# ELU stage of a graph layer: the order of work over pairs of edge groups

**Trace summary.** One profiled execution on the slowest core, in us unless ns is written; L12 is line 12 of the kernel. 1 busy time (PEld: TensorE's weight loads), 2 busy tenths in 40 slices (PEclk: granted clock), 3 DMA queues, 4 the chain that ended last, 5 costly groups with the idle time before them and its releaser, 6 DMA issues.

```text
span 2300.8 us, 55994 instructions
## 1 busy us (share of the span) xinstructions
PE 2137.6 (93%) x14141; PEld 1563.3 (68%) x14141; DVE 1923.2 (84%) x3707; ACT 1260.7 (55%) x1934; POOL 1595.6 (69%) x1647
## 2 busy tenths in 40 slices
PE   5799999999999999999999999999996799999996
PEld 4567666767666676667666666667664688888883
DVE  6779888988888888889888888889875688888886
ACT  5556555555555555556555555555542455555554
POOL 5777777777777777777777777777777455555543
PEclk9999999999999999999999999999997799999997
DMA  7555555655555565555555555555554677777741
GB/s 206 167 175 180 183 182 169 188 169 182 187 183 175 176 188 169 182 178 182 179 182 183 173 181 187 170 182 186 174 171 149 241 251 251 256 244 254 246 160 56
DMA packets 180264, 431.13 MB, mean 187 GB/s; under 512 B 38666, under 2 KB 67978, under 8 KB 180023
## 3 DMA queue, kind: packets, MB, share of 16 engines
q1 hardware_dynamic: 132664, 336.44, 43.0%
q0 software_dynamic: 44512, 91.15, 15.2%
q10 hardware_dynamic: 2848, 0.92, 0.2%
HBM read 318.71 MB, written 109.66 MB: 186 GB/s over the span
## 4 chain that ended last, share of the span: by engine, by line
POOL 56%; PE 21%; issue 19%; DMA 2%; DVE 1%; ACT 1%; DVEq 0%; POOLq 0%; SPq 0%; ACTq 0%
POOL edge_buf L698 56%; PE ps L934 8%; PE ps L923 8%; PE ps L944 2%; DMA edge_buf<-p_table,src_idx 2%; PE ps L998 1%; PE ps L999 0%; DVE edge_buf L1210 0%; PE ps L871 0%; ACT edge_buf L1195 0%; DMA w_all<-in_L_gnn_w 0%; ACT edge_buf L1197 0%; PE ps L887 0%; PE ps L886 0%; PE ps L851 0%
## 5 line engine op out<-in xcount | busy, mean ns | idle before, releaser
L698 POOL DMA_INDIRECT edge_buf<-p_table,src_idx x1391 | 1322.4, 951 | 434.2 <-issue 418.8
L1065 ACT ACTIVATE edge_buf<-ps,vecs 128x512 f32<-128x512 f32 x391 | 268.8, 688 | 721.4 <-PE ps L871 678.8
L1281 DVE TENSOR_SCALAR node_hot_a<-ps,node_id 128x512 fp32r<-128x512 f32 x571 | 406.4, 744 | 54.1 <-PE ps L887 52.8
L1281 DVE TENSOR_SCALAR node_hot_c<-ps,node_id 128x512 fp32r<-128x512 f32 x566 | 402.8, 744 | 49.8 <-PE ps L887 46.1
L851 PE MATMUL ps<-edge_buf,wT 128*128 128x512 f32 x708 | 396.1, 642 | 2.8 <-ACT edge_buf L1065 2.7
L871 PEld LDWEIGHTS ps<-ident,edge_buf 128*128 128x128 f32 x1401 | 171.1, 144 | 312.6 <-DMA edge_buf<-p_table,src_idx 186.9
L733 POOL TENSOR_SCALAR edge_buf<-edge_buf,bn_k 128x1024 f32<-128x1024 f32 x196 | 234.1, 1195 | 206.9 <-PE ps L923 193.6
L1147 ACT ACTIVATE edge_buf<-ps,minus_one 128x1024 f32<-128x1024 f32 x196 | 217.9, 1112 | 190.9 <-PE ps L923 190.9
L871 PE MATMUL ps<-ident,edge_buf 128*128 128x128 f32 x1401 | 221.4, 281 | 94.0 <-DMA edge_buf<-p_table,src_idx 93.4
L1281 DVE TENSOR_SCALAR node_hot_b<-ps,node_id 128x512 fp32r<-128x512 f32 x380 | 273.8, 744 | 37.9 <-PE ps L887 37.9
L1269 DVE BATCH_NORM_STATS2 stats<-edge_buf 128x6 f32<-128x512 f32 x384 | 262.6, 684 | 26.7 <-ACT edge_buf L1065 26.7
(11 more groups left out here) (125 smaller groups left out, 2937.5 us busy)
## 6 DMA issues: line engine op xcount, KB each, us to landing
edge_buf<-in_edge_attr SPq DMA_DIRECT2D x130, 768.0 KB
z_edges<-edge_buf SPq DMA_DIRECT2D x130, 768.0 KB
edge_buf<-z_edges SPq DMA_DIRECT2D x130, 768.0 KB, 4.3
win_rows<-p_table SPq DMA_DIRECT2D x1920, 0.5 KB
edge_buf<-p_table,src_idx POOLq DMA_INDIRECT x1391
edge_buf<-p_table ACTq DMA_DIRECT2D x1280, 0.5 KB
w_all<-in_src SPq DMA_DIRECT2D x37, 256.0 KB
p_table<-x_sb SPq DMA_DIRECT2D x7, 448.0 KB, 2.7
```

Of the source, the lines that this page charges most:

```text
L698: pool.indirect_dma_start(out=g_buf[0:rows, r % U, k * C:(k + 1) * C], out_offset=None, in_=p_dram[:, :], in_offset=bass.IndirectOffsetOnA ...
L1065: act.activation(z_buf[:, n % EB, 0:edges], bank[:, 0:edges], ACT.Identity, bias=vecs[:, 5:6]).then_inc(saved, 1)
L1281: dve.tensor_scalar(node_hot[order % RING], src_bank[j % 2], node_id[:, a:a + 1], None, ALU.is_equal).then_inc(node_hot_dve, 1)
```

**Old kernel.**

| what | value |
|---|---|
| time, median of 3 | 2305.76 us (2304.03 to 2305.95) |
| profiled execution | 2302.57 us |
| its span | 2300.8 us |
| mean granted TensorE clock | 0.976 |
| TensorE busy | 93% |
| VectorE busy | 84% |
| GpSimd busy | 69% |
| ScalarE busy | 55% |

**Reference program.**

```python
h = jnp.maximum(_layernorm(x, axis=-1), 0.0)
# edge part, C = 128, 6250 nodes, 200000 edges, col sorted
h = jnp.concatenate([x[row], edge_attr], axis=1)
h = h @ w1.T + b1
h = jax.nn.elu(batchnorm(h, bn1_w, bn1_b))
s = jax.ops.segment_sum(h, col, num_segments=n)
cnt = jax.ops.segment_sum(jnp.ones((h.shape[0],), h.dtype), col, num_segments=n)
agg = s / jnp.maximum(cnt, 1.0)[:, None]
out = jnp.concatenate([x, agg], axis=1) @ w2.T + b2
return jax.nn.elu(batchnorm(out, bn2_w, bn2_b))
```

**Change tried.** TensorE turns the lines of two pairs, turns the sums of two earlier pairs, and then does the window products of two pairs. ScalarE copies the sums of two pairs at once, ahead of its two exponentials. VectorE loads the bases of four groups at once, and its additions stand between the maxima and the one-hots. The results of the exponential get a buffer for every pair of a turn, the scaled lines have two buffers instead of three, and the tail is treated as a pair of the last turn.

```diff
@@ -81,7 +81,7 @@
     FULL = E // GE
     TURNS = FULL // U
     SHORT = FULL - TURNS * U
-    assert TURNS >= 3 and SHORT == EB and FULL % H == 0
+    assert TURNS >= 3 and SHORT == EB and FULL % H == 0 and PU % 2 == 0 and (SHORT // 2 + 1) % 2 == 0
     LOOPED = TURNS * U
     TAIL_ROWS = (E - FULL * GE) // K
     assert 0 < TAIL_ROWS < P and FULL * GE + TAIL_ROWS * K == E
@@ -239,8 +239,8 @@
         act_rows = t_buf[:, NPS, 0:2 * C].rearrange("p (b c) -> p b c", b=2)
         src_16 = t_buf[:, NPS, GE // 2:GE].bitcast(I16)
         zi_buf = edge_buf[:, 0:U, :]
-        f_buf = g_buf[:, 0:6, :]
-        m_buf = g_buf[:, 6:12, :]
+        f_buf = g_buf[:, 0:4, :]
+        m_buf = edge_buf[:, 2 * EB + 4:2 * EB + 4 + 2 * PU, :]
         hot_bf = sb("hot_bf", [P, NPS, K, WIN], BF16)
         hot_base = next_base()
         one_hot = sb("one_hot", [P, NPS, 2, K, HALF])
@@ -411,6 +411,15 @@
                 turn(it, U)
             turn(TURNS, SHORT)
 
+        def pairs_in(groups):
+
+            return PU if groups == U else SHORT // 2 + 1
+
+        def pair_form(it, q):
+
+            tail = isinstance(it, int) and it == TURNS and q == SHORT // 2
+            return (1, TAIL_ROWS) if tail else (2, P)
+
         def scale_tiles(eng, it, tiles, scale):
 
             eng.wait_ge(ln_ready, it + 1)
@@ -726,25 +735,25 @@
                 m = it * PU + q
                 for c in sorted({2 * q // H, (2 * q + groups - 1) // H}):
                     pool.wait_ge(z_in[c], 16 * (it + 1))
-                wait(pool, lin_turned, m - NPS + 1)
+                wait(pool, lin_turned, m - 2 + 1)
 
             def line_now(it, q, groups, cols):
-                f = q % NPS * 2
+                f = q % 2 * 2
                 pool.tensor_scalar(f_buf[:, f:f + 2, :].rearrange("p a b -> p (a b)")[:, 0:cols],
                                    zi_buf[:, 2 * q:2 * q + 2, :].rearrange("p a b -> p (a b)")[:, 0:cols],
                                    bn_k[:, 1:2], bn_k[:, 4:5], ALU.mult, ALU.add).then_inc(lin_ready, 1)
 
             def turn_c(it, groups):
-                for q in range(groups // 2):
+                pairs = pairs_in(groups)
+                for q in range(pairs):
                     after, slot = norm(it, q + 2, PU)
+                    if it == TURNS and slot >= pairs:
+                        continue
                     following = (after, slot, 2, 2 * GE)
-                    if isinstance(it, int) and it == TURNS and slot == SHORT // 2:
+                    if after == TURNS and slot == SHORT // 2:
                         following = (TURNS, slot, 1, TAIL_E)
-                    ends = isinstance(it, int) and it == TURNS and slot > SHORT // 2
-
-                    if not ends:
-                        line(*following)
-                        line_now(*following)
+                    line(*following)
+                    line_now(*following)
 
             pool.wait_ge(flag_ready, 1)
             wide = pool.value_load(flag[0:1, 0:1], min_val=0, max_val=N)
@@ -928,11 +937,11 @@
                 m = it * PU + q
                 pe.wait_ge(elu_ready, m + 1)
                 pe.wait_ge(hot_ready, m + 1)
-                wait(pe, rows_copied, m)
+                wait(pe, rows_copied, m - q % 2)
                 for k in range(K):
                     for g in range(groups):
-                        last = pe.matmul(ps[g * HALF:(g + 1) * HALF, 4, 0:C], one_hot[0:rows, q % NPS, g, k, :],
-                                         m_buf[0:rows, q % NPS * 2 + g, k * C:(k + 1) * C],
+                        last = pe.matmul(ps[g * HALF:(g + 1) * HALF, 4, q % 2 * C:(q % 2 + 1) * C], one_hot[0:rows, q % NPS, g, k, :],
+                                         m_buf[0:rows, 2 * q + g, k * C:(k + 1) * C],
                                          start=(k == 0), stop=(k == K - 1), tile_position=(0, g * HALF))
                 last.then_inc(win_ready, 1)
 
@@ -944,27 +953,26 @@
                 pe.transpose(ps[:, 6 + q % 2, 0:used], win_rows[0:used, q % 2, :], ident[0:used, 0:used]).then_inc(win_turned, 1)
 
             def turn_c(it, groups):
-                for q in range(groups // 2):
-                    turn_lines(it, q, 2, P)
-                    before, slot = norm(it, q - 2, PU)
-                    if exists(before):
-                        windows(before, slot, 2, P)
-                    before, slot = norm(it, q - 3, PU)
-                    if exists(before):
-                        turn_windows(before, slot, 2)
+                for q in range(0, pairs_in(groups), 2):
+                    turn_lines(it, q, *pair_form(it, q))
+                    turn_lines(it, q + 1, *pair_form(it, q + 1))
+                    for ago in (4, 3):
+                        before, slot = norm(it, q - ago, PU)
+                        if exists(before):
+                            turn_windows(before, slot, 2)
+                    for ago in (2, 1):
+                        before, slot = norm(it, q - ago, PU)
+                        if exists(before):
+                            windows(before, slot, 2, P)
 
             pe.wait_ge(flag_ready, 1)
             wide = pe.value_load(flag[0:1, 0:1], min_val=0, max_val=N)
             with pe.If(wide < WIN):
                 edge_turns(pe, turn_c)
-                turn_lines(TURNS, SHORT // 2, 1, TAIL_ROWS)
-                windows(TURNS, SHORT // 2 - 2, 2, P)
-                turn_windows(TURNS, SHORT // 2 - 3, 2)
                 windows(TURNS, SHORT // 2 - 1, 2, P)
-                turn_windows(TURNS, SHORT // 2 - 2, 2)
                 windows(TURNS, SHORT // 2, 1, TAIL_ROWS)
-                turn_windows(TURNS, SHORT // 2 - 1, 2)
-                turn_windows(TURNS, SHORT // 2, 1)
+                for q in range(SHORT // 2 - 3, SHORT // 2 + 1):
+                    turn_windows(TURNS, q, 2 if q < SHORT // 2 else 1)
             with pe.Else():
                 def slow_group(n, rows):
                     pe.wait_ge(slow_elu, n + 2)
@@ -1141,35 +1149,42 @@
             def exponent(it, q, groups, rows):
                 m = it * PU + q
                 act.wait_ge(lin_turned, m + 1)
-                wait(act, win_ready, m - NPS + 1)
-                f = q % NPS * 2
+                wait(act, win_ready, m - PU + 1)
+                f = 2 * q
                 b = q % 2 * 2
                 act.activation(m_buf[0:rows, f:f + groups, :], ps[0:rows, b:b + groups, :], ACT.Exp,
                                bias=minus_one[0:rows, 0:1]).then_inc(exp_ready, 1)
 
-            def copy_rows(it, q, groups):
+            def copy_rows(it, q):
+
                 m = it * PU + q
-                used = groups * HALF
+                act.wait_ge(win_ready, m + 2)
+                wait(act, win_turned, m)
+                act.activation(win_rows[:, :, :].rearrange("p b c -> p (b c)"), ps[:, 4, 0:2 * C], ACT.Copy).then_inc(rows_copied, 2)
+
+            def copy_last_rows():
+
+                m = TURNS * PU + SHORT // 2
                 act.wait_ge(win_ready, m + 1)
-                wait(act, win_turned, m - 2 + 1)
-                act.activation(win_rows[0:used, q % 2, :], ps[0:used, 4, 0:C], ACT.Copy).then_inc(rows_copied, 1)
+                act.wait_ge(win_turned, m - 1)
+                act.activation(win_rows[:, 0, :], ps[:, 4, 0:C], ACT.Copy).then_inc(rows_copied, 1)
+                act.activation(win_rows[0:HALF, 1, :], ps[0:HALF, 4, C:2 * C], ACT.Copy).then_inc(rows_copied, 1)
 
             def turn_c(it, groups):
-                for q in range(groups // 2):
-                    exponent(it, q, 2, P)
-                    before, slot = norm(it, q - 2, PU)
+                for q in range(0, pairs_in(groups), 2):
+                    before, slot = norm(it, q - 4, PU)
                     if exists(before):
-                        copy_rows(before, slot, 2)
+                        copy_rows(before, slot)
+                    exponent(it, q, *pair_form(it, q))
+                    exponent(it, q + 1, *pair_form(it, q + 1))
 
             act.wait_ge(flag_ready, 1)
             wide = act.value_load(flag[0:1, 0:1], min_val=0, max_val=N)
             act.wait_ge(bn1_ready, 1)
             with act.If(wide < WIN):
                 edge_turns(act, turn_c)
-                exponent(TURNS, SHORT // 2, 1, TAIL_ROWS)
-                copy_rows(TURNS, SHORT // 2 - 2, 2)
-                copy_rows(TURNS, SHORT // 2 - 1, 2)
-                copy_rows(TURNS, SHORT // 2, 1)
+                copy_rows(TURNS, SHORT // 2 - 3)
+                copy_last_rows()
             with act.Else():
                 def slow_group(n, rows):
                     act.wait_ge(slow_in, 16 * (n + 1))
@@ -1383,9 +1398,15 @@
                 hot(one_hot[0:rows, q % NPS, 0:groups, :, 0:WIN].rearrange("p g k w -> p (g k) w"),
                     count(it, 2 * q), groups, rows, iota_row).then_inc(hot_ready, 1)
 
-            def add_window(it, q, g):
+            def load_bases(it, q, groups):
+
```

(48 more changed lines are left out.)

**Effect.** Faster: a run takes 1.4% less time than it did.

The changed kernel takes 2275.7 us (median of 4, 2274.17 to 2276.45) against 2305.86 us: a ratio of 0.9864, 95% interval 0.9851 to 0.9877, some 30 us less.

A forecast was written before the change was run, and what follows sets the result against it. TensorE and VectorE were taken to share the ELU stage's pace; 2.24 us a step falls to about 2.06, set by the slower engine, and 196 steps times 0.18 us give 35 us off: 2271 us, range 2252 to 2294.

The forecast's parts named there:

- VectorE is as near the limit as TensorE: ELU stage, steady stretch: VectorE busy 1.94 of 2.24 us a step, idle 0.30; TensorE and VectorE share the pace.
- A pause of 0.17 us per step goes from TensorE: ELU stage, TensorE's weight loads: one of two tiling-change pauses per step goes, 2.24 us becoming 2.07 and somewhat less.
- the other part of the 2.24 us: ELU stage: part of today's 2.24 us step is TensorE waiting for VectorE; no size given.
- Four bases take about 1.2 us and stick out by 0.2: VectorE, ELU stage: four base loads beside maxima of 1.22 us may stick out 0.2 us once in two steps; 2.04 a step.
- The straight line to four: Four base loads put at about 1.2 us, between one base at about 0.6 us and ScalarE's eight rows at 2.13 us.
- The tighter handshake lies inside the sum: ELU stage: tighter handshake over two bank pairs, counted with the loop's jumps within about 2.06 us a step; no separate size.
- The way to slower: four loads one behind another: VectorE's four loads at 0.6 us each, 2.4 against 1.2 hidden: 2.55 us a step, near 2365 us; slower 0.07.
- 35 us in all: ELU stage: 196 steps times 0.18 us saved take 35 us off the path.

**Why the prediction was right.**

The main cause of the 30 us: VectorE set the pace, and in each step it stood idle while it loaded its second base; with that idle time gone, TensorE could in turn use a step with fewer changes of tiling. In 300 us of the kernel before, VectorE was idle for 40.6 us, and 36.4 of them stood ahead of an addition:

```profile
DVE agg L1392 <- issue: 36.4, 134, 0.4
```

Loading four bases at once, with the order of all engines as before, gave 2286.3 us, 20 us of the 30. That edit takes fewer loads (98 load instructions against 391), takes them beside the maxima and leaves out the tests of the values' bounds (no assertion on their line against 391); how the 20 us divide among the three was not tried. The regrouping on TensorE gave the rest, but only together with VectorE's new order: with the regrouping and the four bases at once, but VectorE's old order, the kernel took 2302.5 us, no different from before.

- **VectorE is as near the limit as TensorE.** Right. Of 2.24 us a step it was idle for 0.30; after, a step is 2.03 us with 1.94 busy. With the loads changed alone, VectorE waits for ScalarE, which it did not in this stretch before, and a step takes 2.16 us, which TensorE's weight loads and pauses fill (252.87 and 47.2 of 300 us), so before the change VectorE was the slower of the two. The chain of waits of before named only TensorE: no wait of TensorE for VectorE's maxima is listed there, and what was lost per turning was small (8.5 us in 46 cases ahead of it, put down to "issue").
- **A pause of 0.17 us per step goes from TensorE.** Right in kind, sized too large. With the products of one pair put back between the turnings of the two, and so two pauses more per double step, the kernel took 2294.2 us, 18.5 us more; its steady step grew by 0.12 us, since undivided blocks run a little slower (0.87 against 0.85 us a pair), so part of a pause comes back. The traces show idle weight loading at each change between 128 and 64 columns: in the 300 us, 0.17 us in the kernel before, 0.13 to 0.17 us in the kernel after, 0.12 us ahead of the products with the regrouping and VectorE's old part. The prediction left TensorE's waiting for VectorE, the other part of the 2.24 us, without a size; the step with the loads changed alone puts it near 0.08 us. The two misses pull opposite ways: 2.07 and somewhat less was forecast, 2.03 measured.
- **Four bases take about 1.2 us and stick out by 0.2.** Right with the loads changed alone, too long for the changed kernel. There the addition stands 1.13 to 1.14 us after the start of the maxima, just as behind the maxima without a load, and nothing sticks out; with the loads changed alone it stands 1.26 to 1.44 us after them, 0.1 to 0.3 us later than without a load. What makes the difference stays open. The straight line to four was drawn from one load of 0.6 us with tests; its other end, 2.13 us for eight rows, also spans two more activations (0.71 and 0.63 us), and ScalarE's load of eight itself took 0.72 us, the median of 160.
- **The tighter handshake lies inside the sum.** The prediction named it and gave it no price. Once TensorE is regrouped it decides whether anything is gained: the second pair's banks are free about 0.1 us before TensorE needs them. With one-hots and an addition between the two maxima TensorE waited 0.2 us and VectorE 0.5 in a double step; with tested single loads there as well the kernel took 2355 us, 49 us more than before.
- **The way to slower: four loads one behind another.** It did not come, but it was real: as four tested single loads at the same place they bring the kernel to 2444.6 us, and untested to 2324.0 us. The prediction's price of 0.6 us each lies between the 0.39 to 0.52 us untested and the 0.67 to 0.82 us tested.
- **35 us in all.** 30 were measured, and that they are so close is in part luck. At the measured 0.21 us a step, 196 steps would give 41 us. From the first instruction behind the edge statistics to the last addition, the traces show 454.3 us before and 419.8 us after, 34.5 us less. So about 6 us are lost where the stage fills and empties, which the prediction did not count: TensorE's waits for GpSimd's lines in the whole run rose from 8.3 to 13.1 us, as this row of the kernel after shows (its last numbers are the idle time before the group and what ended most of it); fewer line buffers and lines asked for in twos would explain it, which was not tried. With two pauses a step in both, the stage of the regrouped kernel was also 4.0 us longer than that of the kernel with the loads alone changed, at the same pace.

```profile
L932 PE MATMUL ps<-ident,edge_buf 128*128 128x128 f32 x1564 | 201.8, 282 | 14.0 <-POOL edge_buf L742 13.1
```

The profiled executions differ by 27.6 us, 6.9 less than the stage does. Ahead of the stage 4.8 us are lost: in that trace the edge statistics were done at 1796.41 us, against 1791.59 us before and 1790.99 to 1793.39 us in the traces of the other kernels, most of which share the changed kernel's first stage. So this looks like spread and not like the change, but one trace of each does not settle it. The other 2.1 us lie behind the last addition.

**What to carry to other kernels.**

When two engines hand banks to each other, the chain of waits may name one of them although the other is behind; look for the one that has no waits except "issue" (here VectorE, 40.6 us idle in 300), and count its idle time in. Loads of values into registers belong in such a sum: take several at once, beside a long instruction of the same engine, here maxima of 1.22 us; this, without the tests, took 20 us off the kernel before. Before grouping work on one engine to save its pauses, put the instructions that free its buffers close together on the other: the same regrouping lost 49 us with VectorE's old order and tested single loads, gained nothing with the old order and four bases at once, and gained 30 us with the new order.

**What the runs showed of the hardware.**

Counted from the start of the maxima ahead of them, four bases loaded singly took VectorE 0.67 to 0.82 us each with the tests of their bounds and 0.39 to 0.52 us without; four at once ended within 1.14 us in the changed kernel and within 1.44 us with the loads changed alone. In the stage's last additions, each of which waits for the one before it, the start-to-start time was 0.82 us with one tested load each, as in these rows of the kernel before:

```profile
2245.08 0.21 DVE L1392 TENSOR_TENSOR agg<-agg,ps 128x48 f32 x1 [0.61 <-DVE agg L1392]
2245.90 0.21 DVE L1392 TENSOR_TENSOR agg<-agg,ps 128x48 f32 x1 [0.61 <-DVE agg L1392]
```

and 0.41 us with none, in the kernel after:

```profile
2215.77 0.21 DVE L1413 TENSOR_TENSOR agg<-agg,ps 128x48 f32 x1 [0.20 <-DVE agg L1413]
2216.17 0.21 DVE L1413 TENSOR_TENSOR agg<-agg,ps 128x48 f32 x1 [0.20 <-DVE agg L1413]
```

TensorE's pause at a change of tiling showed as 0.12 to 0.17 us of idle loading, mostly 0.17, but one more of them a step cost 0.12 us a step. Whether untested single loads, with the old order everywhere, would have hidden behind the one-hots of 0.55 us was not tried.
